# Key-tile differences and their low half move from GpSimd to VectorE

## The diff under test

GpSimd keeps only the additions of exponentials. VectorE makes the difference in two pieces, 192 and 320 columns wide, as (PSUM plus bias) minus the f32 copy `k32`, right after the low half of the first key tile, in phase 3. The PSUM tile of the keys is handed back only after that, where before it was handed back by ScalarE's copy to `k32`. The low half of the difference follows on VectorE in phase 1 of the next slot.

```diff
@@ -229,6 +229,7 @@
         proj_full, proj_free = sem("proj_full"), sem("proj_free")
         small_full, small_free = sem("small_full"), sem("small_free")
         q_hi_ready, k_hi_ready = sem("q_hi_ready"), sem("k_hi_ready")
+        k32_ready = sem("k32_ready")
         k_lo_ready, dk_ready, dk_hi_ready, dk_lo_ready = sem("k_lo_ready"), sem("dk_ready"), sem("dk_hi_ready"), sem("dk_lo_ready")
         unit_zeroed, unit_ready, nmax_joined, nm_ready = sem("unit_zeroed"), sem("unit_ready"), sem("nmax_joined"), sem("nm_ready")
         inverted, inv_spread, o_normed = sem("inverted"), sem("inv_spread"), sem("o_normed")
@@ -390,23 +391,10 @@
             pool.wait_ge(h_stored, 16 * B)
             pool.wait_ge(proj_full, 1)
 
-            def delta(S):
-                pool.wait_ge(proj_free, n_proj["K", S] + 1)
-                pool.wait_ge(dk_lo_ready, S)
-                pool.tensor_tensor(dk[:, :], k32[:, 128:T], k32[:, 0:DK], ALU.subtract).then_inc(dk_ready, 1)
-
-            def delta_low(S):
-                pool.wait_ge(dk_hi_ready, S + 1)
-                pool.tensor_tensor(KL[S % SETS][:, 128:T], dk[:, :], dk_hi[S % 2][:, :], ALU.subtract).then_inc(dk_lo_ready, 1)
-
-            delta(0)
-            delta_low(0)
             for S in range(SLOTS):
                 for u in range(10):
                     half, j = divmod(u, TT)
                     if j == 0:
-                        if S + 1 < SLOTS:
-                            (delta_low if half else delta)(S + 1)
                         continue
                     N = 10 * S + u
                     dst = psum_p[S % 2][:, :, half * HT:(half + 1) * HT]
@@ -764,7 +752,7 @@
                 if wi:
                     act.wait_ge(dk_ready, S)
                     act.wait_ge(k_lo_ready, S)
-                    fn(two(k32), proj[:, :, 0:HT], ACT.Identity, bias=bias).then_inc(proj_free, 1)
+                    fn(two(k32), proj[:, :, 0:HT], ACT.Identity, bias=bias).then_inc(k32_ready, 1)
 
             def delta_high(S):
                 act.wait_ge(dk_ready, S + 1)
@@ -1043,8 +1031,18 @@
                                            ALU.add, ALU.subtract).then_inc(proj_free, 1)
                 else:
                     dve.wait_ge(k_hi_ready, S + 1)
-                    dve.wait_ge(proj_free, n_proj["K", S] + 1)
+                    dve.wait_ge(k32_ready, S + 1)
                     v.tensor_tensor(KL[k][:, 0:128], k32[:, 0:128], KH[k][:, 0:128], ALU.subtract).then_inc(k_lo_ready, 1)
+                    bias = b_scaled[:, 1, S % PAIRS:S % PAIRS + 1]
+                    dve.wait_ge(dk_lo_ready, S)
+                    v.scalar_tensor_tensor(dk[:, 0:HT - 128], proj[:, 0, 128:HT], bias, k32[:, 0:HT - 128], ALU.add, ALU.subtract)
+                    v.scalar_tensor_tensor(dk[:, HT - 128:DK], proj[:, 1, 0:HT], bias, k32[:, HT - 128:DK], ALU.add, ALU.subtract).then_inc(dk_ready, 1)
+                    dve.wait_ge(dk_ready, S + 1)
+                    dve.sem_inc(proj_free, 1)
+
+            def delta_low(S):
+                dve.wait_ge(dk_hi_ready, S + 1)
+                v.tensor_tensor(KL[S % SETS][:, 128:T], dk[:, :], dk_hi[S % 2][:, :], ALU.subtract).then_inc(dk_lo_ready, 1)
 
             def maximum(S, i):
                 t, half = divmod(i, 2)
@@ -1141,6 +1139,8 @@
                         add_output(*outs[p])
                     if top_use(S, p, 1):
                         maximum(*top_use(S, p, 1))
+                    if p == 1 and S + 1 < SLOTS:
+                        delta_low(S + 1)
                     if p == 3 and S + 1 < SLOTS:
                         to_unit(S + 1)
                     if b:
@@ -1153,6 +1153,7 @@
                     maximum(S, i)
                 if S == 0:
                     to_unit(0)
+                    delta_low(0)
             dve.wait_ge(h_stored, 16 * B)
             for S in range(SLOTS):
                 dve_slot(S)
```

## The computation

```python
h = einsum('bhid,oi,od->bho', x, weighted_sum, weight)      # B=8, 512 image tokens, 256 wide
h = concatenate([h, txt], axis=1)                           # 640 tokens in all
n = layernorm(h)
Q, K, V = (einsum('btd,hkd->bthk', n, W) + b for W, b in qkv)   # 16 heads of 64
attn = softmax(einsum('bqhk,bshk->bhqs', Q, K) / sqrt(64))
h = h + einsum('bqhk,hdk->bqd', einsum('bhqs,bshk->bqhk', attn, V), W_O) + b_O
h = h + ffn(layernorm(h))       # 768 wide; 4-bit weight blocks, 16-bit activations, both quantised
```

## The kernel as it stood

| what | value |
|---|---|
| measured time, median of 3 | 2048.65 us |
| profiled execution: time, span | 2059.19 us, 2057.5 us |
| PE busy | 1781.8 us (87%) |
| DVE busy | 1504.7 us (73%) |
| ACT busy | 1117.4 us (54%) |
| POOL busy | 1010.6 us (49%) |
| chain that ended last | PE 60%, issue 16%, DVE 10%, ACT 9%, POOL 4% |
| 300 to 1600 us, inside the attention: PE, DVE, ACT, POOL busy | 1238.87, 984.82, 783.13, 847.72 of 1300.00 us |

### Its profile

The page is one execution under the profiler, slowest core; times in us unless marked ns, Lnnn a source line. Parts: engine busy times, 40 slices in busy tenths (PEclk is TensorE's granted clock), DMA queues, the critical chain, the costliest instruction groups (busy, mean ns, idle before and its releaser), DMA issues.

```text
span 2057.5 us, 40076 instructions
## 1 busy us (share of the span) xinstructions
PE 1781.8 (87%) x14812; PEld 1025.6 (50%) x14812; DVE 1504.7 (73%) x2123; ACT 1117.4 (54%) x1696; POOL 1010.6 (49%) x717
## 2 busy tenths in 40 slices
PE   7885999999998999999899999989998779781069
PEld 6773444544554455455455545545554357440058
DVE  5674677787778777877877776787778556797876
ACT  1322666656565655666566566556556424896700
POOL 0041766666666666666666666666666500231000
PEclk9997999999999999999999999999999989996579
DMA  8341000001000100100010011001001000234533
GB/s 288 126 157 37 8 20 14 19 15 40 14 21 14 40 16 18 33 21 20 15 40 14 17 30 27 16 17 41 14 16 31 28 13 0 114 148 153 181 98 122
DMA packets 68492, 105.78 MB, mean 51 GB/s; under 512 B 11249, under 2 KB 51825, under 8 KB 68337
## 3 DMA queue, kind: packets, MB, share of 16 engines
q1 hardware_dynamic: 56224, 85.43, 13.1%
q10 hardware_dynamic: 10704, 12.99, 1.8%
q0 software_dynamic: 1408, 5.24, 0.8%
HBM read 51.52 MB, written 31.46 MB: 40 GB/s over the span
## 4 chain that ended last, share of the span: by engine, by line
PE 60%; issue 16%; DVE 10%; ACT 9%; POOL 4%; SPq 0%; ACTq 0%; DMA 0%; DVEq 0%; POOLq 0%
PE ps L548 14%; PE ps L562 13%; PE ps L504 10%; PE ps L591 5%; ACT probs L756 4%; PE ps L582 4%; PE ps L688 4%; PE ps L525 4%; POOL psum_p L421 3%; PE ps L450 2%; DVE nmax L1052 2%; PE ps L573 2%; ACT gq L869 2%; ACT ubuf L851 1%; DVE inv L1066 1%
## 5 line engine op out<-in xcount | busy, mean ns | idle before, releaser
L756 ACT ACTIVATE probs<-ps,sc 128x640 f32<-128x640 f32 x640 | 508.7, 795 | 543.1 <-PE ps L548 542.9
L421 POOL TENSOR_TENSOR psum_p<-psum_p,probs 128x640 f32<-128x640 f32 x384 | 594.8, 1549 | 267.6 <-ACT probs L756 252.8
L1052 DVE TENSOR_REDUCE nmax<-ps 128x2 f32<-128x640 f32 x640 | 521.6, 815 | 193.3 <-PE ps L525 185.1
L562 PE MATMUL ps<-probs,v_part 128*64 128x320 f32 x2560 | 421.7, 451 | 0.0
L421 POOL TENSOR_TENSOR psum_p<-probs 128x640 f32<-128x640 f32 x128 | 197.2, 1540 | 227.8 <-ACT probs L756 227.8
L562 PEld LDWEIGHTS ps<-probs,v_part 128*64 128x64 f32 x2560 | 156.9, 137 | 164.7 <-issue 82.8
L525 PE MATMUL ps<-KH,QH 64*128 64x320 f16 x1280 | 195.3, 301 | 50.2 <-DVE nmax L1052 49.2
L548 PE MATMUL ps<-QH,KL 64*128 64x320 f16 x1280 | 192.9, 297 | 0.0
L548 PE MATMUL ps<-QH,dk_hi 64*128 64x320 f16 x1024 | 159.7, 308 | 18.2 <-ACT probs L756 13.8
L688 PE MATMUL ps<-down_hi,oh 128*128 128x256 f16 x240 | 66.7, 278 | 112.3 <-DVE ol L1284 112.3
L548 PEld LDWEIGHTS ps<-QH,dk_hi 64*128 64x128 f16 x1024 | 49.8, 93 | 221.7 <-ACT probs L756 111.5
(11 more groups left out here) (187 smaller groups left out, 3450.7 us busy)
## 6 DMA issues: line engine op xcount, KB each, us to landing
inv_all<-inv SPq DMA_DIRECT2D x504, 40.0 KB, 1.9
xbuf<-x_t SPq DMA_DIRECT2D x32, 512.0 KB, 3.3
u_scratch<-ubuf SPq DMA_DIRECT2D x48, 320.0 KB, 2.2
uin<-u_scratch SPq DMA_DIRECT2D x30, 512.0 KB, 4.4
h_scratch<-h_all POOLq DMA_DIRECT2D x8, 640.0 KB, 3.9
h<-h_scratch SPq DMA_DIRECT2D x8, 640.0 KB, 4.4
h_scratch<-h SPq DMA_DIRECT2D x8, 640.0 KB, 3.5
hin<-h_scratch SPq DMA_DIRECT2D x10, 512.0 KB, 5.0
```

Source lines behind the costliest of these rows:

```text
L421: pool.tensor_tensor(dst, src, probs[:, N % RING, :, :], ALU.add).then_inc(sum_done, 1)
L562: last = mm(av[64 * h:64 * h + 64, :], v_part[S // 2 % 2][:, j, c:c + 64], probs[:, N % RING, h, :], start=j == 0, stop=j == TT - 1)
L756: fn(probs[:, N % RING, :, :], score, ACT.Exp, scale=S_SCORE).then_inc(prob_ready, 1)
L1052: v.tensor_reduce(nmax[:, half, 2 * t:2 * t + 2], peak, op=ALU.max, axis=AX.X, negate=True).then_inc(top_free, 1)
```

## A guess before measuring

The prediction took TensorE to bound the attention, with VectorE the nearer second. A 30 us stall plus 5 us for the low half, less some 10 us of GpSimd relief, made about 24 us: 2072 us, 80% range 2050 to 2096 us.

## On the chip

Run time went up by 3.3%.

The change makes the kernel slower: 2116.37 us, median of four runs (2115.77 to 2118.51), against 2050.96 us for four runs of the kernel before. The ratio is 1.0328, with a 95% interval of 1.0306 to 1.035, that is 63 to 72 us.

The account below looks back on a forecast made before the run.

Parts of the forecast that it names:

- The direction and the path: Attention: slower by over 0.5%, chance 0.67, as work moved to VectorE delays its maximum and so TensorE's next `peak` tile.
- the 5 us put on the low half: Phase 1 on VectorE: low half takes perhaps 0.7 to 1.2 us, mostly within waits for TensorE; 5 us in all.
- VectorE's reading of `peak`: Attention, 300 to 1600 us: 37.6 us of TensorE's idle time are waits for it; VectorE is the nearer second.
- The two pieces of the difference: Phase 3, before the maximum: about 0.9 us against 0.4 us slack, some 0.5 us stall over 62 slots, about 30 us.
- its relief: Attention: GpSimd delays TensorE only through the exponentials, so taking both operations off it gives back about 10 us at most.
- The sum, 24 us: Whole kernel: 30 for the stall plus 5 for the low half, less some 10 for GpSimd's relief, about 24 us slower.

## Review

### Why the prediction was wrong

The forecast was slower, 2072 us, with a range to 2096; the kernel took 2116.37 us. The direction and the path were right. The largest error is one term: the 5 us put on the low half, which had no wait of VectorE for GpSimd in it.

**The main cause.** The low half of the key differences (`KL<-dk,dk_hi`, 512 columns), put on VectorE, waits for GpSimd inside the instruction. It reads two operands from SBUF. In all 55 of the attention's 64 slots (rounds of ten score tiles) that fall between 300 and 1600 us it took 1.785 to 1.792 us, starting about 0.3 us into one of GpSimd's 1.54 us additions of exponentials, which also read SBUF, and ending 0.55 us after that addition. With GpSimd made to wait for it instead, it took 0.68 us in the same place and the kernel 2087.88 us, 28.5 us less than the change as it is (0.64 us in each of 64 slots would be 41 us; the last section says where the rest may stand). Made behind the reciprocal, where GpSimd is idle, it took 0.63 us and the kernel 2088.58 us. Of the 1.15 us by which a slot grew (22.63 to 23.78), 0.64 go with this wait, 0.15 are left for the low half's own work (23.14 against 22.99 us with the low half off VectorE), and 0.36 are the net cost of the difference (22.99 against 22.63 with the difference alone moved).

The Trainium skill, "SBUF — State Buffer", section "Who interferes with whom", states that a VectorE instruction with two SBUF inputs contends with a GpSimd instruction that reads SBUF, and that the second one to issue blocks until the first finishes. The traces agree: 1.79 us behind an addition, 0.63 and 0.68 us without one.

**Step by step.**

- *VectorE's reading of `peak`, the score tile that it takes maxima from, is what TensorE waits for next.* Right. Those waits went from 37.6 to 87.4 us of 1300 us, while waits for exponentials stayed near 10 us (10.9 and 8.8).
- *The low half takes 0.7 to 1.2 us on VectorE, mostly in idle time; 5 us in all.* This is the step that failed, first in its length: it took 1.79 us, 1.1 us of it waiting for GpSimd. The overlap failed with the length. Behind the low half VectorE has a maximum, the reciprocal of 2.13 us and another maximum before TensorE may fill `peak` again. At 0.68 us most of it fits (0.15 us per slot are left over), at 1.79 us it does not. With it alone on VectorE a slot grew by 0.87 us (23.50 against 22.63) and the kernel took 2103.92 us, 51 us more than before, ten times the 5 us.
- *The two pieces of the difference take 0.36 and 0.51 us, stall TensorE for 0.5 us per slot, about 30 us.* The mechanism was right, the sizes low. The pieces took 0.41 and 0.54 us, and the maximum behind them started 1.0 to 1.1 us later, where the forecast had 0.9. The change has one wait there that the forecast left out: VectorE waits for its own second piece before it hands the PSUM tile back. The operation behind the piece starts 0.14 us or more after the piece's end, while in the kernel before the operation at this place mostly started 0.08 us ahead of the end of the one before it. The step of the slot behind grew by 0.67 us (2.93 against 2.26) with the difference alone moved, 43 us over 64 slots.
- *GpSimd can hold TensorE up only through the exponentials, so its relief is 10 us at most.* This failed too, in the route and in the bound. GpSimd also held up VectorE inside operations with two SBUF tensors, and VectorE holds up TensorE. With the difference off GpSimd, VectorE's low half of the attention output (`o_lo`, two SBUF tensors) fell from 1.33 to 0.87 us. In the kernel before, 50 of its 58 executions between 300 and 1600 us started inside GpSimd's difference (one at 939.18, inside 938.66 to 939.93); in the kernel after none starts inside a GpSimd instruction. With the difference alone moved, the first two steps of a slot became 0.28 us shorter, 18 us over 64 slots. They take 5.40 and 5.41 us in the two kernels that make the difference on GpSimd and 5.07 to 5.12 us in the four that make it on VectorE; that `o_lo` is the reason is likely, not shown, as it was not changed by itself.
- *The sum, 24 us.* With the difference alone on VectorE the kernel took 2076.75 us, 24 us over the 2053.1 us before. That agreement is luck: the stall was larger than forecast (43 us for 30), the relief too (18 for 10), and the low half, which the sum has at 5 us, is missing from this run.

The trace of before held the warning: an operation over ten columns (`nmax_all`) took 1.17 us there, longer than one over 640 columns that reads PSUM (0.88 us). It ended 0.02 to 0.03 us after a GpSimd addition in all 58 cases. In the kernel after, where it starts as an addition ends, it takes 0.17 us.

### What to carry to other kernels

Before moving work onto VectorE beside a busy GpSimd, look at where the operands lie. In these traces an operation with two SBUF tensors that starts inside a GpSimd addition costs its own time plus what is left of the addition (0.63 to 0.68 us became 1.79). One with a PSUM operand costs its own time: `QL<-ps,b_scaled,QH` took 0.88 us in all 54 slots of the kernel after between 300 and 1600 us, begun 1.0 us into an addition. A tiny operation with a long duration in the profile is the sign to look for. Where the two do collide, make the engine with slack wait on a semaphore: here an added wait on GpSimd took 28.5 us off, though the kernel stayed 35 us slower than before the change. One collision is left in all of these kernels: `o_norm<-o_raw,inv_all`, two SBUF tensors, takes 1.38 us on average in the kernel after and 0.81 us at its shortest, and starts inside an addition in 54 of 55 cases. What its removal would give was not tried.

### What was not expected of the hardware

The collision is not random. In all 55 slots the low half on VectorE starts 0.292 to 0.296 us into GpSimd's addition, and its duration scatters by 7 ns only. Both follow ScalarE in the timeline: the addition waits for exponentials, and VectorE's last idle time ahead of the low half ends with ScalarE's high half of the queries (`QH`). Either side can pay: the two additions that meet the low half take 3.47 us together against 3.22 us elsewhere, which reads as the second of them waiting for VectorE in turn.

Behind the attention, the stage that reads `u_scratch` back, which none of these kernels changes, took 81.9 us in the trace of before, 69.3 in that of the change, and 73.1 to 80.5 in the experiments (ScalarE's 30 operations on `uin`, first to last start). The attention itself, from its first to its last score tile, grew from 1428.7 to 1497.6 us, 68.9 us; the spans differ by 57.7. The times of the experiments, in which one half of the change was undone or the collision was avoided, lie 5 to 13 us above the 2116.37 us less 64 times the difference of their slots from 23.78 us. Against the trace of the change, the time outside the attention is 4.9 to 11.3 us longer in the other five traces, and this stage 3.8 to 12.6 us longer, so as far as one trace of each can show, most of the missing part stands here. What makes the stage vary was not tried.
